# A graph network on one core: the prelude reordered, with half-precision samples, a later second batch of loads and counts on ScalarE

### What does this kernel compute?

```python
edge_index = jnp.stack([src, dst])        # row, col = src, dst
for l in range(2):
    out_self = x @ Ws[l] + bs[l]
    neigh = x[row] @ Wn[l] + bn[l]
    logits = x[col] @ Wa[l, :D] + neigh @ Wa[l, D:] + ba[l]
    score = sigmoid(logits)[:, None]
    agg, ssum = segment_sum(neigh * score, col), segment_sum(score, col)
    x = layer_norm(gelu(out_self + agg / (ssum + 1e-06)) + x, gamma[l], beta[l])
x = layernorm(x_in + x)
msgs = edge_weight[:, None] * (x @ kernel)[dst]
x = layernorm(x + relu(segment_sum(msgs, src) + bias))
```

### What was edited?

The samples of `dst` that locate the windows are taken in units of a window and rounded, so that `above` and `rise` are half precision and their 13 products on TensorE too. SyncE issues the loads behind the edge weights only when the edge numbers are stored; four of the second layer's loads go to ScalarE's queue, with a semaphore of their own. VectorE forms the first layer's wide weights and copies the turned features ahead of the split of the edge weights, whose steps are spread between later work. TensorE transposes the near keys behind five of the nine wide units. The counts of caught edges, a comparison with a sum on VectorE, become a Sign with a sum behind the Square on ScalarE, and the flag's number changes with it.

```diff
@@ -231,8 +232,10 @@
 
         both_e = cut(P, K)
         parts_e = cut(P, K).bitcast(F16).rearrange("p (k j) -> p k j", j=2)
-        above = cut(P, COLS * P)
-        rise = cut(P, T + 1)
+        above = cut(P, (COLS * P + 1) // 2).bitcast(F16)[:, 0:COLS * P]
+        rise = cut(P, (T + 2) // 2).bitcast(F16)[:, 0:T + 1]
+        halves = cut(P, 2 * T).rearrange("p (a b) -> p a b", a=2)
+        near_q = cut(P, NEAR * SLOTS).rearrange("p (c e) -> p c e", c=NEAR)
         below = cut(P, COLS * T).rearrange("p (c b) -> p c b", b=T)
         C = flat[0:P, 0:-(-T * CW // 4)].bitcast(U8)[:, 0:T * CW].rearrange("p (r c) -> p r c", r=T)
...
@@ -388,7 +392,8 @@
         tiles = "(t p) d -> p t d"
 
         ROWS = ((0, 112), (112, P))
-        LOADS = [16 * 9, 16 * 13]
+        LOADS = [16 * 9, 16 * 9]
+        WIDE_LOADS = [16 * 9, 16 * 5]
 
         KEYS_AT = 5
 
@@ -396,6 +401,7 @@
         NBU = -(-T // 3)
         PART_HALVES = ((0, 8), (8, COLS))
         HALVES = ((NEAR, NEAR + 8), (NEAR + 8, COLS))
+        NEAR_AT = 5
         FIRST_UNITS = [("wide", u, 0) for u in range(NBU)]
         AFTER = {k: [("logit", q, 0) for q in span_of] for k, span_of in enumerate(((0, 1), (2, 3), (4, 5), (6,)))}
         AFTER.update({KEYS_AT + 1 + q: [("edges", q, h) for h in HALVES] for q in range(2)})
@@ -506,10 +512,8 @@
                 sp.dma_start(x_rows[r0:r1], x.rearrange("(p t) d -> p t d", p=P)[r0:r1]).then_inc(x_in_s, 16)
             for r0, r1 in ROWS:
                 sp.dma_start(wgt_e[r0:r1], edge_weight.rearrange(by_k, k=K)[r0:r1]).then_inc(wgt_in, 16)
-            sp.dma_start(wideN[:, 1, 0:D], Wn[1]).then_inc(w_in[1], 16)
-            sp.dma_start(wa2[:, 1, :], Wa[1, D:2 * D].partition_broadcast(D)).then_inc(w_in[1], 16)
-            sp.dma_start(wa1[:, 1:2], Wa[1, 0:D].unsqueeze(1)).then_inc(w_in[1], 16)
-            sp.dma_start(biasN[:, 1, 0:D], bn[1].partition_broadcast(P)).then_inc(w_in[1], 16)
+
+            sp.wait_ge(z_out, 32)
             sp.dma_start(ba_b[:, 1:2], ba[1:2].partition_broadcast(P)).then_inc(w_in[1], 16)
             sp.dma_start(wideS[:, 1, :], Ws[1]).then_inc(w_in[1], 16)
...
@@ -557,10 +561,11 @@
             nc.gpsimd.iota(wins, pattern=[[1, COLS * P]], base=0, channel_multiplier=0, allow_small_or_imprecise_dtypes=True).then_inc(wins_ok, 1)
             nc.gpsimd.iota(small_i, pattern=[[1, D]], base=0, channel_multiplier=0).then_inc(iotas, 1)
             nc.gpsimd.iota(part_i[:], pattern=[[0, 1]], base=0, channel_multiplier=1).then_inc(iotas, 1)
-            nc.gpsimd.iota(win_i[:], pattern=[[WIN * P, COLS]], base=0, channel_multiplier=WIN).then_inc(iotas, 1)
+            nc.gpsimd.iota(win_i[:], pattern=[[P, COLS]], base=0, channel_multiplier=1).then_inc(iotas, 1)
             nc.gpsimd.iota(iota16[:], pattern=[[1, HV]], base=0, channel_multiplier=0, allow_small_or_imprecise_dtypes=True).then_inc(reps, 1)
             nc.gpsimd.memset(minus_mid[:], -(KEYS - 1) / 2).then_inc(half_ok, 1)
             nc.gpsimd.memset(minus_half[:], -0.5).then_inc(half_ok, 1)
+            nc.gpsimd.memset(limit[:], KEYS * KEYS / 4).then_inc(half_ok, 1)
 
             pool.wait_ge(z_out, 32)
             pool.wait_ge(bidx_ok, 1)
...
@@ -863,7 +868,7 @@
             features_turned(0)
             pe.wait_ge(w_in[0], LOADS[0])
             pe.wait_ge(wide_ok, 1)
-            for i in range(len(FIRST_UNITS)):
+            for i in range(NEAR_AT):
                 unit(pe, i)
 
 
@@ -874,6 +879,8 @@
                 for c in range(NEAR):
                     last = edge_transpose(pe, (4, 7)[a], c, a, c)
                 last.then_inc(near_ps, 1)
+            for i in range(NEAR_AT, len(FIRST_UNITS)):
+                unit(pe, i)
 
             pe.sem_inc(A_bank, FREE_A)
             for G in range(READY[0]):
@@ -1082,7 +1089,18 @@
             act.wait_ge(z_ok, 1)
             for r0, r1 in ROWS:
                 act.dma_start(z_table.rearrange(by_rows, b=T)[r0:r1], both_e[r0:r1]).then_inc(z_out, 16)
-
+            act.dma_start(wideN[:, 1, 0:D], Wn[1]).then_inc(wide1_in, 16)
+            act.dma_start(wa2[:, 1, :], Wa[1, D:2 * D].partition_broadcast(D)).then_inc(wide1_in, 16)
+            act.dma_start(wa1[:, 1:2], Wa[1, 0:D].unsqueeze(1)).then_inc(wide1_in, 16)
+            for r0, r1 in ROWS:
+                act.dma_start(biasN[r0:r1, 1, 0:D], bn[1].partition_broadcast(r1 - r0)).then_inc(wide1_in, 16)
+
+            def features_copied(l):
+                for q in range(1, BANKFULS, 2):
+                    act.wait_ge(xt_ps, l * BANKFULS + q + 1)
+                    nc.scalar.copy(turned(l, q), bank_of_turned(q)).then_inc(xt_sa, 1)
+
+            features_copied(0)
 
             act.wait_ge(scaled_ok, 1)
             nc.scalar.copy(parts_e[:, :, 0], scaled).then_inc(parts_ok, 1)
@@ -1091,13 +1109,6 @@
             act.wait_ge(parts_ok, 2)
             for r0, r1 in ROWS:
                 act.dma_start(w_table.rearrange(by_rows, b=T)[r0:r1], parts_e.rearrange("p k j -> p (k j)").bitcast(F32)[r0:r1]).then_inc(w_out, 16)
-
-            def features_copied(l):
-                for q in range(1, BANKFULS, 2):
-                    act.wait_ge(xt_ps, l * BANKFULS + q + 1)
-                    nc.scalar.copy(turned(l, q), bank_of_turned(q)).then_inc(xt_sa, 1)
-
-            features_copied(0)
             act.wait_ge(w_in[0], LOADS[0])
 
             act.wait_ge(above_ok, 1)
@@ -1113,19 +1124,24 @@
             act.wait_ge(bidx_ok, 1)
             act.wait_ge(weights_ok, 1)
             act.wait_ge(wide_ok, L)
-            act.wait_ge(half_ok, 2)
+            act.wait_ge(half_ok, 3)
+            def catch(h, c0, c1):
+
+                key = key16[:, c0:c1, :]
+                nc.scalar.activation(key, key, ACT.Square, bias=minus_mid[:]).then_inc(square_ok, 1)
+                act.wait_ge(square_ok, h + 1)
+                nc.scalar.activation(key, key, ACT.Sign, bias=limit[:], scale=-1.0, accum_out=caught[:, h:h + 1]).then_inc(caught_ok, 1)
+
             for G in range(READY[0]):
                 count_copies(act, G)
                 if G == KEYS_AT:
 
-                    key = key16[:, 0:NEAR, :]
-                    nc.scalar.activation(key, key, ACT.Square, bias=minus_mid[:]).then_inc(square_ok, 1)
+                    catch(0, 0, NEAR)
                 for u in AFTER.get(G, []):
                     copy_unit(act, UNIT_NO[u])
                     if u == ("edges", 1, HALVES[1]):
                         act.wait_ge(un_ps, UNIT_NO[u] + 1)
-                        key = key16[:, NEAR:COLS, :]
-                        nc.scalar.activation(key, key, ACT.Square, bias=minus_mid[:]).then_inc(square_ok, 1)
+                        catch(1, NEAR, COLS)
 
             fast = is_fast(act)
             with act.If(fast == 1):
@@ -1464,15 +1480,20 @@
                 steps[0] += 1
                 dve.wait_ge(dchain, steps[0])
 
+            def first_of(v):
+                return v.rearrange("p (b e) -> p b e", e=BLOCK)[:, :, 0]
+
 
             nc.vector.memset(rise[:, T:T + 1], 1.0)
             dve.wait_ge(wins_ok, 1)
+            dve.wait_ge(dst_in, 64)
+            link(nc.vector.tensor_scalar(samp[:], dst_e[:, 0:1], 1.0 / WIN, None, ALU.mult))
+            nc.vector.tensor_scalar(above, wins, samp[:], None, ALU.is_gt)
             dve.wait_ge(prev_0, 1)
-            dve.wait_ge(dst_in, 64)
-            first_of = [v.rearrange("p (b e) -> p b e", e=BLOCK)[:, :, 0] for v in (dst_e, prev_e)]
-            link(nc.vector.tensor_scalar(samp[:], dst_e[:, 0:1], 1.0 / WIN, None, ALU.mult))
-            link(nc.vector.tensor_tensor(rise[:, 0:T], first_of[0], first_of[1], ALU.subtract))
-            nc.vector.tensor_scalar(above, wins, samp[:], None, ALU.is_gt).then_inc(above_ok, 1)
+            link(nc.vector.tensor_scalar(halves[:, 0, :], first_of(dst_e), 1.0 / WIN, -0.25, ALU.mult, ALU.add))
+            link(nc.vector.tensor_scalar(halves[:, 1, :], first_of(prev_e), 1.0 / WIN, -0.25, ALU.mult, ALU.add))
+            link(nc.vector.tensor_scalar(halves, halves, ROUND, -ROUND, ALU.add, ALU.add))
+            nc.vector.tensor_tensor(rise[:, 0:T], halves[:, 0, :], halves[:, 1, :], ALU.subtract).then_inc(above_ok, 1)
 
 
             dve.wait_ge(src_in, 32)
@@ -1480,7 +1501,7 @@
 
             dve.wait_ge(iotas, 3)
             link(nc.vector.tensor_copy(first_t[:], win_i[:]))
-            link(nc.vector.tensor_scalar(first_z[:], first_t[:], float(N), None, ALU.mult))
+            link(nc.vector.tensor_scalar(first_z[:], first_t[:], float(WIN * N), None, ALU.mult))
             link(nc.vector.tensor_copy(iota_f[:], small_i))
             link(nc.vector.tensor_copy(part[:], part_i[:]))
             link(nc.vector.tensor_scalar(ident[:], iota_f[:], part[:], None, ALU.is_equal))
@@ -1493,22 +1514,8 @@
             link(nc.vector.tensor_scalar(bidx_f[:], bidx_f[:], -float(T + 1), 0.0, ALU.add, ALU.max))
             nc.vector.tensor_scalar(bidx[:], bidx_f[:], float(LASTB), float(BLOCK), ALU.min, ALU.mult).then_inc(bidx_ok, 1)
 
-
```

(58 more changed lines are left out.)

### What does the profiler show before the change?

How to read it: one execution, slowest core, us unless ns; L and a number is a source line. 1 busy time by engine, 2 the same in 40 slices (tenths; PEclk the granted TensorE clock), 3 DMA queues, 4 the chain that set the end, 5 groups by cost and what they waited for, 6 DMA issues and landing times.

```text
span 871.8 us, 21233 instructions
## 1 busy us (share of the span) xinstructions
PE 727.9 (83%) x8662; PEld 624.2 (72%) x8662; DVE 755.5 (87%) x1140; ACT 550.5 (63%) x981; POOL 88.0 (10%) x82
## 2 busy tenths in 40 slices
PE   4454978778786799999889984899999999999992
PEld 4434977768786789899788874777776777777761
DVE  2798999899999877767897889889999999999846
ACT  1257667867767677777968763675555655555545
POOL 1783000100100000000110012000000000000003
PEclk9775899899999899999999995899999999999996
DMA  8510000000000020000000000000000000000003
GB/s 218 121 28 16 2 1 2 2 2 2 1 2 2 2 59 2 15 2 1 1 1 2 1 1 2 2 2 2 2 2 0 0 0 0 0 0 2 2 1 77
DMA packets 15686, 12.56 MB, mean 14 GB/s; under 512 B 2944, under 2 KB 14345, under 8 KB 15484
## 3 DMA queue, kind: packets, MB, share of 16 engines
q1 hardware_dynamic: 12207, 8.65, 4.2%
q0 software_dynamic: 2080, 1.69, 0.8%
q10 hardware_dynamic: 1322, 1.13, 0.5%
HBM read 9.03 MB, written 2.40 MB: 13 GB/s over the span
## 4 chain that ended last, share of the span: by engine, by line
PE 43%; DVE 38%; ACT 8%; issue 6%; POOL 2%; DMA 2%; SPq 0%; DVEq 0%; ACTq 0%
DVE hot L1155 16%; PE ps L773 14%; PE ps L637 11%; DVE score_bufs L1172 10%; PE ps L753 7%; PE ps L762 6%; DVE nb L1315 2%; PE ps L616 2%; DMA arena<-in_edge_weight_dram 2%; ACT score_bufs L935 2%; DVE stats L1219 1%; POOL rstd L550 1%; ACT xs L947 1%; DVE xa L1326 1%; ACT L935 1%
## 5 line engine op out<-in xcount | busy, mean ns | idle before, releaser
L637 PE MATMUL ps<-nb,score_bufs 125*125 125x129 f32 x2500 | 317.9, 282 | 62.9 <-DVE score_bufs L1172 61.6
L637 PEld LDWEIGHTS ps<-nb,score_bufs 125*125 125x125 f32 x2500 | 295.2, 192 | 79.8 <-DVE score_bufs L1172 67.2
L1155 DVE TENSOR_TENSOR hot<-edge_pairs,iota 128x3200 f16<-128x3200 bf16 (+1 forms) x252 | 319.1, 1311 | 16.4 <-PE ps L616 9.1
L935 ACT ACTIVATE score_bufs<-ab,nb 125x625 f32<-125x625 f32 x250 | 197.7, 819 | 48.4 <-PE ps L637 47.6
L1172 DVE TENSOR_TENSOR score_bufs<-score_bufs,arena 125x625 f32<-125x625 f32 x250 | 194.1, 802 | 37.1 <-ACT score_bufs L935 36.4
L773 PE MATMUL ps<-arena,hcur 125*128 125x500 f32 (+1 forms) x350 | 146.4, 544 | 0.2 <-ACT arena L1014 0.2
L1014 ACT COPY arena<-ps 125x500 f32<-125x500 f32 (+1 forms) x175 | 85.9, 537 | 82.6 <-PE ps L762 82.1
L1006 ACT ACTIVATE arena<-ps 125x450 f32<-125x450 f32 x189 | 90.1, 528 | 54.6 <-PE ps L753 54.2
L921 ACT CAST arena<-ps 125x450 uint8<-125x450 f32 x189 | 84.6, 528 | 60.8 <-PE ps L616 60.8
L753 PEld LDWEIGHTS ps<-nb,hot 128*128 128x128 f16 x3150 | 94.9, 97 | 27.4 <-issue 17.0
L753 PE MATMUL ps<-nb,hot 128*128 128x50 f16 x3150 | 98.0, 186 | 17.5 <-DVE nb L1315 11.2
(11 more groups left out here) (126 smaller groups left out, 399.0 us busy)
## 6 DMA issues: line engine op xcount, KB each, us to landing
so<-in_x_dram SPq DMA_DIRECT2D x1, 1400.0 KB
xs<-in_x_dram SPq DMA_DIRECT2D x1, 1400.0 KB
out_dram<-so SPq DMA_DIRECT2D x6, 224.0 KB
hot<-in_x_dram SPq DMA_DIRECT2D x1, 1120.0 KB
arena<-in_dst_dram SPq DMA_DIRECT2D x2, 350.0 KB
arena<-in_src_dram SPq DMA_DIRECT2D x1, 350.0 KB
arena<-in_edge_weight_dram SPq DMA_DIRECT2D x1, 350.0 KB
edge_numbers<-arena ACTq DMA_DIRECT2D x1, 350.0 KB
```

The source lines that it names most:

```text
L637: last = pe.matmul(ps[0:P, SUM_BANK[c] + k // 3, (k % 3) * (D + 1):(k % 3 + 1) * (D + 1)], SC[n % RING][:, k * P:(k + 1) * P], nbl[:, r, 0 ...
L935: nc.scalar.activation(SC[n % RING], ab[:, j * JC:(j + 1) * JC], ACT.Sigmoid, bias=NB[l][:, r, B:B + 1]).then_inc(B_s, 1)
L1155: return nc.vector.tensor_tensor(to.rearrange("q w (v u) -> q w v u", u=2), at.rearrange("q (w u) -> q w u", u=2).unsqueeze(2).to_broadcas ...
```

### How long did it take before?

| | |
|---|---|
| time, median of 3 runs | 876.46 us (875.26 to 877.42) |
| profiled execution: its own time / its span | 873.58 us / 871.8 us |
| mean granted clock of TensorE | 0.939 |
| busy: TensorE / VectorE / ScalarE / GpSimd | 727.9 / 755.5 / 550.5 / 88.0 us |
| chain that ended last: TensorE / VectorE / ScalarE | 43% / 38% / 8% |
| attention loop begins (first one-hot behind the flag) | 84.54 us |

### Faster or slower?

The edit hardly moved the run time (-0.24%).

| | before | after |
|---|---|---|
| median of 10 runs | 876.47 us | 874.53 us |
| range | 875.26 to 878.57 | 870.85 to 876.89 |
| span of the profiled execution | 871.8 us | 873.5 us |
| attention loop begins (first one-hot behind the flag) | 84.54 us | 83.95 us |

The ratio is 0.9976 (95% interval 0.9965 to 0.9988): a gain of 1.0 to 3.1 us by the interval, 1.9 us by the medians. It is real but only about 0.2% of the time, and half of the 4.0 us forecast. The profile of before is of one execution of 873.58 us, shorter than all ten timed ones, so the two spans do not measure the gain.

What follows compares the result with a forecast made beforehand. Before the attention loop starts at 84.5 us, VectorE, fed by loads and TensorE, was taken as almost the whole chain. 4.9 minus 1.5 plus 0.6 is 4.0 us off, giving 872.5 us, between 868.3 and 876.0 us.

Steps and rivals of the forecast that it cites:

- feature copies first: Before the attention loop, VectorE copies the turned features first, so TensorE's node products begin near 24.3 us, 6.7 us earlier.
- 1.8 us given back ahead of the first one-hot: Weight operations between products and TensorE's stop after five of nine units cost 1.8 us; first one-hot about 4.9 us earlier.
- the early store alone shortens nothing: Ahead of the row load that starts the transposes, earlier store and half-precision samples alone save nothing, only keeping gathers ahead.
- the counts: Catch moved from VectorE to ScalarE: the sign adds about 1.5 us to the chain, against 0.6 us saved at the end.
- the way to the other side: Sign needs table loads in the counting stretch while late near edges stop TensorE: about 879.5 us; slower was given 0.08.

### Why was the prediction right in its direction and its gain twice too large?

**What decided the outcome.** The change gained 1.9 us (ratio 0.9976, interval 0.9965 to 0.9988) where 4.0 us were forecast, because the edges that GpSimd fetches were late for engines that the new order brings to them earlier. A set of loads is held back until the edge numbers are stored. They are let go at 20.5 us, just when GpSimd starts to fetch the near edges, and these fetches then took 9.3 us to land (median). With the loads held until the near edges had landed, the fetches took 3.4 us; but then the far edges came late, and the kernel was no faster than the change (873.97 us). With the loads held until every column was fetched, and nothing else altered, VectorE waited for no edges any more: the attention loop began at 79.1 us instead of 83.95 and the kernel took 869.8 us (ratio to before 0.9923, interval 0.9899 to 0.9947). That the late fetches came from the loads is thus shown, not argued, for nothing but the loads was moved. The hold as such is not to blame: with no hold at all the near fetches took 7.6 us, the loop began at 83.69 us and the kernel took 873.66 us. The Trainium skill, page "DMA: Bandwidth & Descriptors", section "Queues, rings and completion order", says that each DMA engine takes turns, packet by packet, between the queues that have work for it. The runs agree as far as a fetch is slower beside the loads (9.3 us) than without them (3.4 us); they do not show the turns.

**Right: feature copies first.** The prediction let the node products begin 6.7 us earlier, near 24.3 us. They began at 25.19 us instead of 31.00, 5.8 us earlier; the feature rows themselves arrived 0.8 us later in that profile (transposes from 18.72 instead of 17.92 us).

**The step that failed: 1.8 us given back ahead of the first one-hot.** The prediction took 1.8 us off the earlier products, for weight operations between them and for TensorE's stop behind its fifth unit until the near keys exist. It was 4.9 us: of the 5.8 us, 0.92 were left (first one-hot at 41.41 instead of 42.33 us). The term was too small because the prediction took the near edges to be there when VectorE comes to them, since the gathers would keep "ahead of the keys". VectorE stood 3.68 us for them instead and TensorE 6.88 us behind its fifth unit. After that stop the granted clock was at the lower level (0.50 from 32 to 40 us), and the last 20 products took 4.64 us; with the loads held until every column was fetched they took 2.43. So the 50 products cost 3.56 + 4.64 = 8.20 us where they had cost 8.06: the slow stretch at their start (a clock of 0.50 to 0.54 from 28 to 36 us before) only moved to their end. The order makes a late fetch dearer: with the near keys behind all nine units, and the fetch still late, the loop followed the near keys 2.4 us sooner. The profile of before could have warned. Its near fetches took 6.8 us (median), the third landed near 32.4 us, and nobody waited only because their keys were not taken before 37.37 us; the new order asks for them at 30.4 us. Whoever moves a consumer forward must ask when its data lands, not only whether it waits now.

**Hardly tested: the early store alone shortens nothing.** The store was not early: GpSimd's first fetch started at 20.84 us, before at 20.92. The transposes did still start with the arrival of the feature rows, as the prediction said. With the hold taken out the store landed at 20.81 us instead of 20.51 and the loop began at 83.69 us instead of 83.95, a difference within the scatter of the profiles. The half-precision samples were not measured by themselves.

**Right in mechanism: the counts.** Forecast were 1.5 us lost on ScalarE and 0.6 us saved at the end. With the counts back on VectorE the profile has 1.65 us less in the one place and 0.78 us more in the other, 0.9 us net. The timed ratio of that kernel (0.9989, 0.9973 to 1.0005) can't confirm it.

**Not met: the way to the other side.** It had two parts, and the 879.5 us named for it come with no sum. Late near edges that leave TensorE standing after its fifth unit happened. Table loads for the sign did not: it starts 0.02 us after the square ends (72.90 to 72.92 us). The Trainium skill, page "ScalarE activation tables: per-element evaluation and per-set limits", section "What a function is on this engine", says that only functions of different sets need a load between them, of 1283 ns. The trace has a table load of 1.28 us at 84.22 us, ahead of the loop's first sigmoid, and none in the counting stretch:

```profile
84.22 1.28 ACT L942 ACT_TABLE_LOAD   x1 [1.01 <-PEq L736]
```

**What stays open.** The profiles put the loop's start only 0.59 us earlier, the timed runs are 1.0 to 3.1 us faster; so more than half of the timed gain of 1.9 us has no account here. The landing of the near fetch shifts from run to run (with the counts back on VectorE and the same loads the wait for it was 2.85 us instead of 3.68), but how it is spread over the timed runs was not measured. Nor was the loss of about 2.8 us between 166 and 539 us of the profiled execution, beside a granted clock of 0.83 instead of 0.89 at 280 to 310 us, followed further: the instructions there are the same.

### What carries over to other kernels?

Bulk loads that run beside small transfers can make them late, and a wait that holds the loads back has a second end: look at what starts on the same event, for the loads will run against that. Hold them until the last small transfer that someone waits for has landed. Held only to the first one, they made the next one late, and the loop began where it had begun before (83.93 and 83.95 us). Before work is moved ahead of other work, read when its input lands, and put what needs no late input in front.

### What did the runs show of the hardware?

The near edges, fetched by GpSimd a column at a time, landed in 3.3 to 3.7 us with few other transfers under way (a DMA share of 0.08 to 0.41 from 20 to 32 us) and in 9.3 to 10.0 us in the change, beside bulk loads (a share of 0.86 to 1.16 from 24 to 36 us). Ahead of the thirteenth fetch GpSimd stood for no cause that the profile names: 2.81 us before, 4.78 us in the change, 2.58 us with no hold, 5.12 us with the loads held to the near fetch, 2.55 us with them held to the end; the cause was not looked for.
